# Position products in bf16, the router's tail at earlier units, and the first routed product ahead of the last shared down

## The chip, the core and the metric

The kernel runs on one core of a Trainium2 chip. The core has TensorE (PE, matrix products into PSUM), VectorE (DVE), ScalarE (ACT), GpSimd (POOL), SyncE (SP, which here only issues transfers) and 16 DMA engines. The metric is the device time of one execution in microseconds, as a median of several. Times inside the trace count from the start of its span.

## What is computed

A small vision tower over 16 images of 36 patches (T = 592 tokens of width 256, with a class token each): patch embedding, a quantised attention, a mixture of experts, two further attention layers and a last binary product. The change is in the mixture of experts. Cut to that:

```python
xt = layernorm(h).reshape(b * s, d)
probs = softmax(xt @ router_w + router_b)          # 8 experts
rw, ids = top_k(probs, 2)
rw = rw / (sum(rw) + 1e-20)
y = 0
for e in range(8):
    w_e = sum(where(ids == e, rw, 0))
    y = y + w_e * ((silu(xt @ gate_w[e]) * (xt @ up_w[e])) @ down_w[e])     # F = 688
y = y + (silu(xt @ sh_gate_w) * (xt @ sh_up_w)) @ sh_down_w                 # shared expert
```

## The kernel before

Each engine has its own instruction list, written out by hand; semaphores (`S("name")`) join them, and an engine does its list strictly in order. Tokens stand in TT = 5 tiles of 128. Every fp32 product of the experts is split into three: high by high, high by low and low by high parts (`split3`, lines 1540 to 1544), with ACT making the high parts and DVE (for activations) or POOL (for weights) the low ones.

**The shared expert** runs over all tokens. F is cut into FC = 6 chunks, the tokens into two halves, which gives NH = 12 units `u`. For each unit PE does `shared_gate_up` (12 products, 6 in the last chunk, whose gate and up share one weight tile). Then ACT does silu (L564), DVE the multiply in PSUM (L1029), ACT the high part `hsh` (L568) and DVE the low part `hsl` (L1034), which raises `hl`. PE's unit `u` waits for `hl` of unit `u-2`, as two sets of PSUM banks take turns. After each odd unit from 3 on PE does one `shared_down` of 15 products, and two more stand at the end, chunk 5 after the loop.

**The router.** DVE ranks the logits (`router_compare`, before unit 0) into `sel_e`, a 0/1 table of 5 tiles by 8 experts. After unit 1 PE sums it over tokens with a triangular table and with ones: that gives each token its position in its expert's rows (bank 7). DVE turns this into row numbers (`destinations`, after unit 1), and POOL scatters the tokens into `xg_d` with ten indirect transfers (L1287), then goes on with the low parts of the weights (L1250). SP reads each expert's rows back (`load_rows`, L400). The rest of the router's work on DVE is `router_probs` (8 instructions), `overflow` (2), `sources` (7, which makes the row numbers for collecting results near the end) and `weights_of_each` (5). The dictionary `steps` says after which unit each runs.

**The routed experts.** Each takes CAP = 256 rows. At unit NH-2 PE turns the rows of expert 0 (`turn(0)`), ACT and DVE split them (`gathered_hi`, `gathered_lo`, the latter raises `xgl`), and ACT converts two pieces of weights before it goes on to unit 11. Then for each of 48 chunks `g` PE does `gate_up` (12 or 6 products) and, two chunks behind, `down` (6). `gate_up` waits for `hl`, so that its PSUM bank (4 + g % 3) is free. After expert 0's first chunks DVE also adds the shared result to `h` (`add_shared`, L1008).

## Time and profile before

| | us |
|---|---|
| median of 3 executions | 360.13 (359.45 to 365.41) |
| profiled execution | 359.47 |
| its span in the trace | 357.7 |
| PE busy (matrix products) | 331.9, 93% |
| DVE busy | 226.1, 63% |
| ACT busy | 172.5, 48% |
| POOL busy | 135.1, 38% |

The span runs from the first to the last instruction; what the profiled execution's time has beyond it (1.8 us) lies around the program. PE's products are pipelined: a record of 0.28 us does not mean that the next starts 0.28 us later, so the spacing of starts is what one costs. An fp32 product has two records. Idle time of an engine matters only where another engine, or the end, waits for it.

### The profile page before, as it was taken

What the parts mean: (1) busy time and instruction counts of PE and PEld (TensorE: products, weight loads), DVE (VectorE), ACT (ScalarE), POOL (GpSimd) and SP (SyncE); (2) the same over time, 40 slices, a digit from 0 to 9 for tenths busy, and PEclk for the clock granted to TensorE, in tenths of its full rate; (3) what the DMA queues carried; (4) which work ended last, traced back from release to release, by engine and by line L of the source; (5) the groups of instructions that cost most, each with busy time, mean ns of one, the idle gap of its engine ahead of it and who ended that gap; (6) DMA issues with size and microseconds to landing.
All of it is one profiled execution on the core that took longest, in us unless ns stands there. A gap on an engine that the chain in (4) does not pass through costs nothing.

```text
span 357.7 us, 8402 instructions
## 1 busy us (share of the span) xinstructions
PE 331.9 (93%) x3520; PEld 276.8 (77%) x3522; DVE 226.1 (63%) x577; ACT 172.5 (48%) x370; POOL 135.1 (38%) x75
## 2 busy tenths in 40 slices
PE   7999999898999597999999999997989999898996
PEld 5785578775799496999989999997637776677864
DVE  1299889997864542645754554535864788656764
ACT  1205874365431133677476767633017781586600
POOL 5201049200427703778677777745710001000010
PEclk9999999899899988999999999999899999999998
DMA  7990005200202512366657666029000000000002
GB/s 268 407 389 11 2 4 166 90 4 1 79 36 101 165 67 88 104 204 194 222 164 235 220 200 197 32 80 303 28 2 0 2 4 3 0 3 2 4 2 68
DMA packets 16016, 37.09 MB, mean 104 GB/s; under 512 B 1930, under 2 KB 9729, under 8 KB 15976
## 3 DMA queue, kind: packets, MB, share of 16 engines
q1 hardware_dynamic: 14576, 33.68, 28.5%
q0 software_dynamic: 960, 2.43, 2.1%
q8 instruction: 29, 0.48, 0.5%
q10 hardware_dynamic: 440, 0.41, 0.4%
q14 instruction: 11, 0.09, 0.1%
HBM read 30.76 MB, written 5.75 MB: 102 GB/s over the span
## 4 chain that ended last, share of the span: by engine, by line
PE 60%; DVE 19%; ACT 10%; issue 6%; POOL 1%; DMA 1%; another core or an unknown queue 1%; POOLq 0%; ACTq 0%; DVEq 0%
PE ps L1542 9%; PE ps L1544 9%; PE ps L1543 8%; PE ps L1741 5%; PE ps L1751 3%; PE ps L1837 2%; DVE ps L1029 2%; PE ps L1813 2%; PE ps L1341 2%; PE ps L1874 2%; ACT w0h L540 2%; PE ps L1435 1%; ACT stage_l L474 1%; PE ps L1336 1%; PE ps L1846 1%
## 5 line engine op out<-in xcount | busy, mean ns | idle before, releaser
L1029 DVE TENSOR_TENSOR ps<-gact,ps 128x256 f32<-128x256 f32 (+3 forms) x60 | 26.2, 437 | 43.0 <-ACT gact L564 40.0
L1250 POOL TENSOR_TENSOR w0l<-raw,w0h 128x1536 fp32r<-128x1536 f32 (+1 forms) x12 | 39.9, 3326 | 29.4 <-ACT w0h L540 29.4
L1262 POOL TENSOR_TENSOR rstd<-vtmp,cst 128x3 f32<-128x3 f32 (+1 forms) x8 | 6.7, 838 | 116.0 <-DVE vtmp L738 63.4
L1250 POOL TENSOR_TENSOR w1l<-raw,w1h 128x1536 fp32r<-128x1536 f32 (+1 forms) x12 | 39.7, 3316 | 10.7 <-ACT w1h L540 9.8
L564 ACT ACTIVATE gact<-ps 128x256 f32<-128x256 f32 (+3 forms) x60 | 23.2, 386 | 28.9 <-PE ps L1544 24.2
L568 ACT ACTIVATE hrh<-ps 128x256 fp32r<-128x256 f32 (+1 forms) x48 | 18.4, 383 | 31.6 <-DVE ps L1029 30.6
L1034 DVE TENSOR_TENSOR hrl<-ps,hrh 128x256 fp32r<-128x256 f32 (+1 forms) x48 | 20.3, 423 | 18.4 <-ACT hrh L568 18.0
L1329 PE MATMUL ps<-cst 128*128 128x512 f32 x62 | 27.9, 595 | 0.0
L1542 PE MATMUL ps<-xg0h,w1h 128*128 128x256 f32 x88 | 26.5, 301 | 0.0
L1542 PE MATMUL ps<-xg1h,w0h 128*128 128x256 f32 x88 | 25.6, 291 | 0.0
L1543 PE MATMUL ps<-xg0l,w1h 128*128 128x256 f32 x88 | 25.6, 291 | 0.0
L1544 PE MATMUL ps<-xg0h,w1l 128*128 128x256 f32 x88 | 25.5, 290 | 0.0
L1543 PE MATMUL ps<-xg1l,w0h 128*128 128x256 f32 x88 | 24.9, 283 | 0.0
L1544 PE MATMUL ps<-xg1h,w0l 128*128 128x256 f32 x88 | 24.9, 283 | 0.0
L1329 PEld LDWEIGHTS ps<-cst 128*128 128x128 f32 x62 | 11.5, 190 | 11.8 <-issue 11.5
L1542 PE MATMUL ps<-xTh,w0h 128*128 128x296 f32 x44 | 14.9, 338 | 3.8 <-DVE hsl L1034 3.5
L540 ACT ACTIVATE w0h<-raw 128x768 fp32r<-128x768 f32 (+1 forms) x24 | 18.0, 801 | 0.0
L1542 PEld LDWEIGHTS ps<-xg0h,w1h 128*128 128x128 f32 x88 | 17.5, 199 | 0.5
L540 ACT ACTIVATE w1h<-raw 128x768 fp32r<-128x768 f32 (+1 forms) x24 | 17.8, 799 | 0.0
L1543 PEld LDWEIGHTS ps<-xg0l,w1h 128*128 128x128 f32 x88 | 17.7, 201 | 0.0
L1544 PEld LDWEIGHTS ps<-xg0h,w1l 128*128 128x128 f32 x88 | 17.6, 200 | 0.0
L1542 PEld LDWEIGHTS ps<-xg1h,w0h 128*128 128x128 f32 x88 | 16.8, 191 | 0.5
(302 smaller groups left out, 945.1 us busy)
## 6 DMA issues: line engine op xcount, KB each, us to landing
raw<-in_wexp SPq DMA_DIRECT2D x18, 768.0 KB, 4.3
raw<-in_wexp SPq DMA_DIRECT2D x9, 640.0 KB, 4.3
xg_d<-zero SPq DMA_DIRECT2D x8, 256.0 KB, 10.2
xgs<-xg_d SPq DMA_DIRECT2D x8, 256.0 KB, 4.5
stage_l<-in_xT SPq DMA_DIRECT2D x6, 320.0 KB, 4.8
yg_d<-y SPq DMA_DIRECT2D x7, 256.0 KB, 3.3
stage_l<-in_tokW SPq DMA_DIRECT2D x6, 128.0 KB, 5.1
wq_l<-in_wql SPq DMA_DIRECT2D x1, 640.0 KB
```

The lines of the kernel that those rows point to most:

```text
L540: A(wset[x % 2][0][:, o:o + n], raw[:, o:o + n], ACT.Copy).then_inc(S("w_hi"), 1)
L564: A(gact[i % 2][rows_of(c), 0:n], gate[:, 0:n], ACT.Silu).then_inc(S("silu"), 1)
L568: A(dst[rows_of(c)], product, ACT.Copy).then_inc(S("hh"), 1)
L1029: V.tensor_tensor(up, gact[i % 2][rows_of(c), 0:n], up, ALU.mult).then_inc(S("hm"), 1)
L1034: V.tensor_tensor(dst[r], product, hi[r].bitcast(F32), ALU.subtract).then_inc(S("hl"), 1)
L1250: nc.gpsimd.tensor_tensor(wset[x % 2][1][w], raw[w], wset[x % 2][0][w].bitcast(F32), ALU.subtract).then_inc(S("w_lo"), 1)
L1329: M(bank(b), ones, cst[:, 0:BK], start=True, stop=True)
L1542: M(dst, a[0], b[0], start=start, stop=False, skip_group_check=skip)
L1543: M(dst, a[0], b[1], start=False, stop=False, skip_group_check=skip)
L1544: return M(dst, a[1], b[0], start=False, stop=stop, skip_group_check=skip)
L1741: last = M(dst, w["wq"][:, k, q, :], xnT[:, k, hf * HT:(hf + 1) * HT], start=(k == 0), stop=(k == DC - 1))
L1751: M(bank(4 + u % 3)[:, 0:HT], mean16, unit(sqr, u), start=True, stop=True).then_inc(S("ms_mm"), 1)
```

## The change

Three things are changed.

1. `sel_e` becomes a bf16 table, and a new bf16 table `trib` holds the triangle and the ones (both exact). POOL fills it behind the load of the constants. The sums by tile and the totals are taken by one chain of products into 48 columns of bank 7, so that there are 6 bf16 products in place of 10 fp32 ones. The count on DVE goes to `key` first, and the total is read from columns 40 to 47.
2. `steps` on DVE: `router_probs` runs after unit 2 (before: 3), `overflow` and `sources` after unit 3 (5 and 6), `weights_of_each` after unit 4 (8). They issue no transfers.
3. On PE, `gate_up(0, 0)` stands ahead of the last `shared_down`. It waits for `hl` of NH-3 (unit 8, which last used its bank) and not for all units; chunks 1 and 2 still wait for NH.

```diff
--- before.py
+++ after.py
@@ -172,7 +172,8 @@
         le = sb("le", [P, TT, E])
         gt = sb("gt", [P, TT, E, E])
         eq = sb("eq", [P, TT, E, E])
-        sel_e = sb("sel_e", [P, TT, E])
+        sel_e = sb("sel_e", [P, TT, E], BF16)
+        trib = sb("trib", [P, 2, P], BF16)
         wts = sb("wts", [P, TT, E])
         wover = sb("wover", [P, E, TT])
         slot = sb("slot", [P, TT, E])
@@ -931,9 +932,9 @@
                 link(V.tensor_tensor(eq3, eq3, lt.rearrange("p e f -> p (e f)").unsqueeze(1).to_broadcast(
                     [P, TT, E * E]), ALU.mult))
                 link(V.tensor_tensor(gt3, gt3, eq3, ALU.add))
-                link(V.reduce_sum(sel_e[:, :, :], gt[:, :, :, :], AX_X))
+                link(V.reduce_sum(key[:, :, :], gt[:, :, :, :], AX_X))
                 valid = cst[:, C_VALID:C_VALID + TT].unsqueeze(2).to_broadcast(each)
-                V.scalar_tensor_tensor(sel_e[:, :, :], sel_e[:, :, :], 2.0, valid, ALU.is_lt,
+                V.scalar_tensor_tensor(sel_e[:, :, :], key[:, :, :], 2.0, valid, ALU.is_lt,
                                        ALU.mult).then_inc(S("sel"), 1)
 
             def destinations():
@@ -948,7 +949,7 @@
                 V.scalar_tensor_tensor(to_lo[:, :], both[:, :], 1.0, first[:, :], ALU.subtract,
                                        ALU.subtract).then_inc(S("to"), 1)
                 V.tensor_scalar(to_hi[:, :], first[:, :], 1.0, None, ALU.subtract).then_inc(S("to"), 1)
-                link(V.reduce_max(total[:, :], bank(7)[:, 64:64 + E], AX_X))
+                link(V.reduce_max(total[:, :], bank(7)[:, TT * E:(TT + 1) * E], AX_X))
                 V.tensor_scalar(over[:, :], total[:, :], float(CAP), None, ALU.is_gt).then_inc(S("over"), 1)
 
             def router_probs():
@@ -1052,11 +1053,11 @@
                 V.tensor_copy(y32[e % 2].rearrange("p s d -> p (s d)"), bank(DOWN[e])).then_inc(S("y_out"), 1)
 
             router_compare()
-            steps = {1: destinations, 3: router_probs, 5: overflow, 6: sources, 8: weights_of_each}
+            steps = {1: [destinations], 2: [router_probs], 3: [overflow, sources], 4: [weights_of_each]}
             for u in range(NH):
                 shared(u, u // 2, u % 2)
-                if u in steps:
-                    steps[u]()
+                for step in steps.get(u, ()):
+                    step()
                 if u == NH - 2:
                     gathered_lo(0)
             for e in range(E):
@@ -1242,6 +1243,8 @@
                 pool.wait_ge(S("wabs"), i + 1)
                 nc.gpsimd.tensor_tensor(x[:, 0, :], x[:, 0, :], x[:, 1, :], ALU.add).then_inc(S("folded"), 1)
             pool.wait_ge(S("d_tables"), 16)
+            nc.gpsimd.tensor_copy(trib[:, 0], cst[:, C_TRI:C_TRI + P]).then_inc(S("tri"), 1)
+            nc.gpsimd.memset(trib[:, 1], 1.0).then_inc(S("tri"), 1)
 
             def weights_lo(x, part):
                 o = WOFF[part]
@@ -1606,7 +1609,7 @@
                 if c == 0:
                     pe.wait_ge(S("xgl"), e + 1)
                     pe.wait_ge(S("w_lo"), 3 * e + 5)
-                pe.wait_ge(S("hl"), NH + g - 2 if g >= 3 else NH)
+                pe.wait_ge(S("hl"), NH + g - 2 if g >= 3 else NH if g >= 1 else NH - 3)
                 for part in parts_of(c):
                     for k in range(DC):
                         last = split3(bank(4 + g % 3)[:, part * CAP:(part + 1) * CAP],
@@ -1643,15 +1646,12 @@
 
                     pe.wait_ge(S("sel"), 1)
                     sel2 = sel_e[:, :, :].rearrange("p t e -> p (t e)")
-                    M(bank(7)[:, 0:TT * E], cst[:, C_TRI:C_TRI + P], sel2, start=True, stop=False,
-                      skip_group_check=True)
-                    for t in range(TT - 1):
-                        last = M(bank(7)[:, (t + 1) * E:TT * E].rearrange("p (t e) -> p t e", e=E), ones,
-                                 sel_e[:, t, :].unsqueeze(1).to_broadcast([P, TT - 1 - t, E]),
-                                 start=False, stop=(t == TT - 2), skip_group_check=True)
+                    pe.wait_ge(S("tri"), 2)
+                    M(bank(7)[:, 0:TT * E], trib[:, 0], sel2, start=True, stop=False, skip_group_check=True)
                     for t in range(TT):
-                        last = M(bank(7)[:, 64:64 + E], ones, sel_e[:, t, :], start=False, stop=(t == TT - 1),
-                                 skip_group_check=True)
+                        last = M(bank(7)[:, (t + 1) * E:(TT + 1) * E].rearrange("p (t e) -> p t e", e=E), trib[:, 1],
+                                 sel_e[:, t, :].unsqueeze(1).to_broadcast([P, TT - t, E]),
+                                 start=False, stop=(t == TT - 1), skip_group_check=True)
                     last.then_inc(S("pos_mm"), 1)
                 if u == NH - 2:
                     turn(0)
@@ -1659,10 +1659,12 @@
                     pe.wait_ge(S("lg_shift"), 1)
                 if u % 2 == 1 and u >= 3:
                     shared_down(u - 3, u // 2 - 1)
+            gate_up(0, 0)
             shared_down(NH - 2, FC - 1)
             for g in range(FC * E):
                 e, c = divmod(g, FC)
-                gate_up(e, c)
+                if g >= 1:
+                    gate_up(e, c)
                 if g >= 2:
                     down(g - 2)
                 if c == 2 and e + 1 < E:
```

## Rows read from the trace of the kernel before

**Rows 1.** Table of stretches: busy PE, PEld, DVE, ACT, POOL; clock, DMA, GB/s.

```profile
98.50:125.90 27.40, 22.71 (x164) 21.29 (x164) 15.45 (x46) 6.78 (x18) 16.14 (x12) 1.00 0.33 107
125.90:129.30 3.40, 3.40 (x17) 3.40 (x16) 1.47 (x7) 0.83 (x2) 0.00 (x0) 0.50 0.23 92
129.30:139.50 10.20, 7.79 (x62) 7.46 (x62) 3.40 (x7) 4.12 (x8) 3.45 (x1) 1.00 0.00 0
139.50:142.90 3.40, 3.40 (x19) 3.40 (x18) 0.47 (x2) 0.84 (x3) 0.00 (x0) 0.50 0.73 231
```

**Rows 2.** Waits from 100 to 140 us: total, times, longest.

```profile
ACT gact L564 <- PE ps L1544: 10.9, 5, 4.5
...
PE ps L1542 <- DVE hsl L1034: 5.9, 3, 3.0
```

**Rows 3.** Timeline of PE: start, us, line, operation, [idle before].

```profile
107.47 0.30 PE L1542 MATMUL ps<-xTh,w0h 128*128 128x296 f32 x1
...
110.78 0.28 PE L1542 MATMUL ps<-w0h,hsh 128*128 128x256 f32 x1
...
112.57 0.30 PE L1542 MATMUL ps<-xTh,w0h 128*128 128x296 f32 x1
...
120.59 0.40 PE L1542 MATMUL ps<-xTh,w0h 128*128 128x296 f32 x1 [0.45 <-DVE hsl L1034]
...
125.54 0.40 PE L1542 MATMUL ps<-xTh,w0h 128*128 128x296 f32 x1 [3.03 <-DVE hsl L1034]
...
130.59 0.30 PE L1542 MATMUL ps<-xTh,w0h 128*128 128x296 f32 x1
...
137.01 0.38 PE L1542 MATMUL ps<-w0h,hsh 64*128 64x256 f32 x1 [2.41 <-DVE hsl L1034]
...
139.00 0.39 PE L1542 MATMUL ps<-xg0h,w1h 128*128 128x256 f32 x1
...
141.33 0.41 PE L1542 MATMUL ps<-xg0h,w1h 128*128 128x256 f32 x1
...
143.46 0.28 PE L1542 MATMUL ps<-xg0h,w1h 128*128 128x256 f32 x1
```

**Rows 4.** Timeline of PE: bf16 transposes, position products, unit 2.

```profile
79.36 0.96 PE L1496 MATMUL ps<-identb,yqb 128*128 128x128 bf16 x14
...
100.14 0.31 PE L1646 MATMUL ps<-sel_e,cst 128*128 128x40 f32 x2
...
102.29 0.38 PE L1542 MATMUL ps<-xTh,w0h 128*128 128x296 f32 x1
```

**Rows 5.** Timeline of DVE in the shared expert.

```profile
100.59 0.47 DVE L1034 TENSOR_TENSOR hsl<-ps,hsh 128x296 fp32r<-128x296 f32 x1 [0.48 <-ACT hsh L568]
...
109.29 0.20 DVE L964 TENSOR_TENSOR wts<-le,lmx 128x40 f32<-128x40 f32 x1
...
120.45 2.55 DVE L978 TENSOR_TENSOR base<-sel_e,cst 128x40 f32<-128x40 f32 x1
...
124.07 0.46 DVE L1029 TENSOR_TENSOR ps<-gact,ps 128x296 f32<-128x296 f32 x1
```

**Rows 6.** Timeline of POOL in the shared expert.

```profile
109.36 0.96 POOL L1287 DMA_INDIRECT xg_d<-xn,to_lo  x1 [0.30 <-issue]
...
116.58 6.35 POOL L1250 TENSOR_TENSOR w1l<-raw,w1h 128x1280 fp32r<-128x1280 f32 x2
```

**Rows 7.** Timeline of ACT in the shared expert.

```profile
118.59 0.42 ACT L564 ACTIVATE gact<-ps 128x296 f32<-128x296 f32 x1 [4.47 <-PE ps L1544]
...
133.00 0.60 ACT L572 ACTIVATE xg0h<-ps 128x512 fp32r<-128x512 f32 x1
...
135.09 0.41 ACT L564 ACTIVATE gact<-ps 64x296 f32<-64x296 f32 x1
```

**Rows 8.** Row loads: issue of the first two, landing of all.

```profile
119.90 0.95 SPq L400 DMA_DIRECT2D xgs<-xg_d  x2
...
DMA to landing us min/median/max: 4.2/4.5/7.0
```

## The prediction

> **What bounds the kernel now.** I read the page first, then one table of stretches, then the waits and the chain of waits over the shared expert, and last the timeline of each engine there. TensorE (PE) is the busiest engine, and the table by stretch shows where it is not busy [rows 1]: in the 27.4 us from 98.50 it works 22.71, from 129.30 to 139.50 it works 7.79 of 10.2, while the routed experts that follow run without a gap worth the name. The last column but two is the granted clock: 1.00 (2.4 GHz) in most rows, but 0.50 (1.2 GHz) for 3.4 us from 125.90 and again from 139.50. Each of these two comes after a stretch in which PE stood still for 2.4 to 3.0 us. So the loss of this stage is idle time, and the slow clock behind it. The waits name two sources [rows 2]: ScalarE (ACT) waits 10.9 us for products of PE, the longest 4.5, and PE waits 5.9 us in three pieces for `hsl`, VectorE's (DVE's) last step of a unit.
>
> A unit is 12 products (6 in the last pair), a down is 15. From 107.47 to 110.78 PE runs two units: 1.655 us for one. From 110.78 to 112.57 it runs a down: 1.79 us [rows 3]. Everything below moves these blocks.
>
> **Part 1: position products.** Ten fp32 products, recorded as 20, hold PE from 100.14 to 102.29, 2.15 us [rows 4]. Six bf16 ones take their place. No row has a bf16 product of 8 to 40 columns; the nearest is the turning of `yqb` with 128 columns, 14 records in 0.96 us, of which the last takes about 0.22, so 0.74 / 13 = 0.057 us apart: 6 x 0.057 = 0.34 us. The other end is the old spacing, 2.15 / 20 = 0.11 us, so 0.65. I take 0.34: the weights are of the same type and size as in the bf16 row. Gross gain 1.8 us (1.5 at the other end). Unit 2 then waits for `hsl` of unit 0, which DVE begins at 100.59 and ends near 101.07 [rows 5], so it starts at 101.1 in place of 102.29 and the gain on PE is 1.2 us. The tensor engine page of the Trainium skill (TensorE: Matmul & The Clock Gate, Back-to-back issue gap) gives about 81 ns a product at 128 columns; by it the six take 0.49 us, and since unit 2 waits until 101.1 anyway the result is the same.
>
> DVE gains nothing from it. It is in unit 1 until 102.4 and begins the destinations then, as before; the scatter on GpSimd (POOL) starts when it did, 104.0. The two POOL instructions that build `trib` (128x128 and 128x128) stand behind the constants' load, where POOL idles for 12 us ahead of its first `rstd`; uncovered they would cost under 1 us. The wait for `tri` on PE is over 80 us old by then: nothing.
>
> **Part 2: router's tail earlier.** Before, DVE begins the sources step after unit 6, at 120.45. Its first instruction, which reads two SBUF tiles, takes 2.55 us where its like takes 0.20 (109.29) [rows 5]. POOL is in the low halves of the weights from 116.58 for 6.35 us, to 122.93, and DVE's instruction ends just after [rows 6]. Six more steps follow, and unit 7's multiply comes at 124.07. So PE, done with unit 8 at 122.25, starts unit 9 at 125.53. Moved to unit 3, the same seven steps run near 109 to 111, where POOL issues its scatter: `wts<-le,lmx` at 109.29 reads two SBUF tiles beside the issue at 109.36 and takes 0.20, and POOL's issue takes 0.96. So the block goes and 7 x 0.23 = 1.6 us of DVE work is paid elsewhere. The SBUF page of the Trainium skill (SBUF — State Buffer, Who interferes with whom) says that a VectorE instruction with two SBUF inputs and a GpSimd one that reads SBUF take one port in turns, whole instructions at a time; the 2.55 us row agrees.
>
> Where the work goes it delays. By unit: probs (8 steps, 1.85 us) after unit 2, overflow and sources (9 steps, 2.1) after unit 3, weights (5 steps, 1.1) after unit 4. I follow DVE, ACT and PE with 0.5 us per step of a unit: `hsl` of unit 3 comes at 108.7, PE (free at 107.9) waits 0.9; of unit 4 at 112.3, PE free at 112.1; of unit 5 at 114.85, PE free at 114.0. Of the 1.2 us of part 1 there is 0.4 left at unit 5 and nothing (-0.2) at unit 7. In this region the gain of part 1 pays for the steps of part 2.
>
> Then comes a stretch that I can't explain from code. ACT takes up unit 6 at 118.59 [rows 7], though PE, whose next unit the waits of DVE would let start at 114.6, had its last product out by 114.4: 4.2 us late (the 4.5 in rows 2 is this wait). PE itself falters from 116 to 118.5. It happens while POOL scatters or just behind, and ends 2 us after POOL has gone on to the weights at 116.58 [rows 6]. The scatter doesn't move, so I leave unit 6 at 118.59 and unit 8 at 120.59. From there: multiply of unit 7 at 120.55 (ACT has its silu at 120.35), `hsl` at 121.97, so unit 9 follows unit 8 at once: 120.59 + 1.655 + 0.03 = 122.27, against 125.53: **3.26 us**. With PE going on, the slow clock from 125.90 falls away: unit 9 and its down took 125.53 to 130.59 = 5.06 and take 1.655 + 1.79 = 3.45: **1.61 us**. Unit 10 starts at 125.72, 4.87 earlier. The rows of expert 0, loaded by two issues at 119.90 with at least 4.2 us to land [rows 8], are there from 124.1 on, the second set near 124.9, and `turn(0)` asks at 126.5: 1.6 us of slack.
>
> **Part 3: first routed product ahead of the last down.** Now PE idles 2.41 us before 137.01, since ACT puts `xg0h` (133.00) and two pieces of weights ahead of unit 11's silu (135.09) [rows 3, 7]. All of this comes 4.89 earlier: silu at 130.20, last down at 132.12. PE is done with the down before at 129.58. `xg0l` is ready at about 129.45, unit 8 is done long before, and parts 0 and 1 of the weights' low halves (`w_lo` of 5) are there once POOL's first piece after 116.58 is done. So `gate_up(0,0)`, 12 x 0.12 = 1.45 us, runs from 129.58 to 131.03 in the gap and delays nobody; PE then waits 1.1 us. The next block, `gate_up(0,1)`, starts at 132.12 + 1.93 = 134.05. Before, it started at 141.33 (139.00 and 2.33 at the low clock) [rows 3]. That is 7.28: of it 4.89 from above, 1.45 the reorder, 0.9 the clock. The rest of the second slow stretch, 141.33 to 142.9, falls too: the block after started at 143.46 and starts at 135.5. **Sum 7.96 us.**
>
> What comes behind: the weights of expert 1 (ACT at 128.7, POOL at 130.3) move with ACT, and all later loads wait for semaphores of these engines, so the shift is kept to the end. DVE meets `add_shared(0)` behind unit 12 and waits for the last down until 134.3; its next multiply is due at 135.7, so the cover is 1.0 us.
>
> The profiled execution took 359.47 us (span 357.7), 0.66 under the median of 360.13. 359.47 - 7.96 = 351.5, and I add 0.3, half of that offset, since the next median may lie above its profile too: **351.8 us**.
>
> **Rivals.** *The late signals go or shrink.* If unit 6 is taken up when PE is done with it (114.4), PE reaches unit 8 at 118.3: 2.3 us more, 349.5. For it: nothing but that no code asks for the delay. Against: the wait is in the rows, and the scatter beside it is unchanged.
>
> *The low clock stays once.* PE still idles 1.1 us before 132.12 and 0.45 at 120, and falters before. For it: PE isn't free of gaps. Against: in rows 3 it fell behind gaps of 2.4 and 3.0 us, and not behind the one at 120. One stretch of 3.4 us costs 1.5 to 1.6: 353.4.
>
> *The gain is given back behind.* ACT and POOL convert weights for the next experts; if part 0 or 1 of expert 1 is late, `gate_up(1,0)` waits; both engines are busy for most of the experts. Expert 1's part 1 would be ready at about 137.4, needed at 145: against it. If the down-stream kept 3 to 5 us: 355.8.
>
> *Slower.* The tail's 22 steps now run beside the scatter. If they hold up POOL's issue, the scatter, the weights behind it and SP's row loads (behind the weights' semaphore) are late together. Slack at `turn(0)` is 1.6 us, and it needs about 9.6 us of delay to undo the gain; 22 steps fully in the way are 22 x 0.23 = 5.1 us. The steps of the probs ran in that stretch before, and POOL's issues stayed 0.96 long [rows 6]. It decides only if each step costs POOL over twice its own length; at three times, 15.2 - 9.6 = 5.6 us over the time of before: 365. The page on SBUF (Trainium skill, SBUF — State Buffer, the "DVE blocks DMA" trap) says that a VectorE copy in a two-port mode shuts GpSimd out of writing descriptors; the moved steps would then stretch the scatter, and the rows of the probs show no such stretch.
>
> *It doesn't do what it says:* with PE late for other reasons the reorder buys nothing (1.45 less, 353.2); I count it with the clock's case.
>
> **How the numbers follow.** Forecast 0.50; late signals gone 0.15; low clock or reorder lost 0.20; given back 0.12; slower 0.03. The range takes the first three and the better half of the fourth: 348.9 to 355.1. A measurement of this kernel tells about 2% (7.2 us) from no change, so the line is 352.9. Under it lie the forecast with most of its spread and the better rival: 0.62. Between it and 367: 0.35. Slower: 0.03.
>
> **What would show it.** Position products: six records, about 0.35 us. Sources step: no instruction above 0.3 us. Unit 9 right behind unit 8, clock 1.00 from 98.5 to the end of the experts. `gate_up(0,0)` ahead of the last down with about 1 us of idle between. PE's `gate_up(0,2)` near 135.5. Wrong if ACT takes up units 5 and 6 at quite other times, if the granted clock falls at 129 to 140, or if PE shows waits in experts 0 to 2.

## The result, and the profile after

| | before | after |
|---|---|---|
| profiled execution | 359.47 us (span 357.7) | 347.98 us (span 346.1) |
| median, executions taken with the prediction | 362.97 (356.54 to 365.41, 10 executions) | 353.42 (350.05 to 363.27, 10) |
| median in the first comparison below | 360.09 (356.52 to 365.17, 23) | 352.80 (349.38 to 359.60, 6) |

The ratio after / before is 0.9821 (95% interval 0.9766 to 0.9876) in the executions taken with the prediction, and 0.9688 (0.9627 to 0.9749) in the comparison below. Ratios leave disturbed executions out and medians don't, so the two need not divide alike. Forecast were 351.8 us and a ratio of 0.977. The kernel is faster by 1.8% in one comparison and by 3.1% in the other: more than zero in both. The line of 2% that the prediction drew lies between them, so a gain of over 2% is not settled by the two together.

The two profiled executions lie 11.5 us apart, more than forecast. To see where, I take three marks in both traces: the start of unit 0, the first routed product (`ps<-xg0h,w1h`) and the first `down` of expert 0.

| | before | after | gain |
|---|---|---|---|
| unit 0 starts | 95.34 | 93.87 | 1.47 |
| unit 0 to first `down` | 49.55 | 41.71 | 7.84 |
| from there to the end of the span | 212.8 | 210.5 | 2.2 |

Only the middle row belongs to the change; the forecast for it was 7.96. The first row is luck of the execution, as the runs show. Of the last, 1.69 is a stretch at half clock that fell into the last products of before's profile (10.10 us from their start to the end of the span) and not into after's (8.41). In the other traces of the two kernels this last stretch takes 210.1 to 212.5, in no order by kernel. So times below are counted from unit 0's start, written u0.

The table of stretches of after, with the columns and bounds of [rows 1]:

```profile
95.10:98.50 3.40, 3.40 (x21) 3.36 (x19) 3.19 (x11) 1.68 (x2) 0.00 (x0) 0.75 0.52 204
98.50:125.90 27.40, 23.89 (x178) 22.58 (x177) 14.27 (x52) 7.91 (x20) 16.19 (x12) 1.00 0.36 116
125.90:129.30 3.40, 3.40 (x30) 3.40 (x30) 1.56 (x4) 2.89 (x5) 0.54 (x1) 1.00 0.02 7
129.30:139.50 10.20, 9.25 (x77) 8.92 (x76) 4.78 (x12) 5.83 (x13) 6.72 (x3) 1.00 0.51 155
```

From 98.5 on the granted clock is 1.00: both half-clock stretches of [rows 1] are gone, and between 129.3 and 139.5 PE works 9.25 us where it worked 7.79.

The timeline of PE in after, answering [rows 3] and [rows 4]:

```profile
98.54 0.19 PE L1650 MATMUL ps<-sel_e,trib 128*128 128x40 bf16 x1
98.58 0.27 PE L1652 MATMUL ps<-sel_e,trib 128*128 128x40 bf16 x5
99.67 0.40 PE L1545 MATMUL ps<-xTh,w0h 128*128 128x296 f32 x1 [0.82 <-DVE hsl L1035]
...
107.05 0.41 PE L1545 MATMUL ps<-xTh,w0h 128*128 128x296 f32 x1 [0.42 <-DVE hsl L1035]
...
112.73 0.41 PE L1545 MATMUL ps<-xTh,w0h 128*128 128x296 f32 x1 [0.34 <-DVE hsl L1035]
...
119.04 0.40 PE L1545 MATMUL ps<-xTh,w0h 128*128 128x296 f32 x1 [0.71 <-DVE hsl L1035]
...
128.07 0.30 PE L1545 MATMUL ps<-xg0h,w1h 128*128 128x256 f32 x1
...
130.63 0.38 PE L1545 MATMUL ps<-w0h,hsh 64*128 64x256 f32 x1 [0.95 <-DVE hsl L1035]
...
132.61 0.39 PE L1545 MATMUL ps<-xg0h,w1h 128*128 128x256 f32 x1
...
134.14 0.28 PE L1545 MATMUL ps<-xg0h,w1h 128*128 128x256 f32 x1
```

The six bf16 products take 0.31 us from the first start to the last end (forecast 0.34, before 2.15), and unit 2 then waits 0.82 for `hsl`. Unit 8 starts at 119.04, 25.17 behind u0, and was at 25.25 before. Unit 9 follows it without a wait; the 3.03 us of [rows 3] are gone. The first routed product stands in the gap ahead of the last down, and 0.95 us of idle are left there (forecast 1.1).

The timelines of DVE, ACT and POOL in after, answering [rows 5], [rows 6] and [rows 7]:

```profile
107.44 0.20 DVE L979 TENSOR_TENSOR base<-sel_e,cst 128x40 f32<-128x40 bf16 x1
...
109.61 0.41 ACT L565 ACTIVATE gact<-ps 128x296 f32<-128x296 f32 x1
...
117.11 0.42 ACT L565 ACTIVATE gact<-ps 128x296 f32<-128x296 f32 x1 [4.93 <-remote]
...
114.24 0.91 POOL L1290 DMA_INDIRECT xg_d<-xn,to_hi  x1 [0.30 <-issue]
115.18 6.36 POOL L1253 TENSOR_TENSOR w1l<-raw,w1h 128x1280 fp32r<-128x1280 f32 x2
```

The first instruction of the sources step takes 0.20 us and not 2.55. Unit 6 is taken up by ACT at u0 + 23.24 (before 23.25, the row at 118.59), so the long wait stayed where it was. But unit 5 is taken up at 109.61, u0 + 15.74, where before it was u0 + 17.41. That is new, and the prediction had no term for it.

### The profile page after: what moved, and what is told of

The parts are those of the page before. It is cut to its first block, busy times and chain, and to the rows that moved or that the text cites. A ratio compares the mean times of both kernels' runs of the same rounds, so it can differ in the third digit from the quotient of the medians.

```text
span 346.1 us, 8375 instructions
## 1 busy us (share of the span) xinstructions
PE 323.6 (94%) x3506; PEld 270.3 (78%) x3508; DVE 224.3 (65%) x577; ACT 173.0 (50%) x370; POOL 135.6 (39%) x77
## 4 chain that ended last, share of the span: by engine, by line
PE 55%; DVE 20%; ACT 11%; issue 6%; DMA 3%; POOL 2%; another core or an unknown queue 1%; POOLq 0%; ACTq 0%; DVEq 0%
PE ps L1545 7%; PE ps L1547 7%; PE ps L1546 7%; PE ps L1743 5%; PE ps L1753 3%; PE ps L1839 2%; DVE ps L1030 2%; PE ps L1815 2%; PE ps L1344 2%; ACT w0h L541 2%; DMA yrowhi<-yg_d,of_hi 2%; PE ps L1438 2%; PE ps L1332 2%; ACT stage_l L475 1%
## 5 line engine op out<-in xcount | busy, mean ns | idle before, releaser
L565 ACT ACTIVATE gact<-ps 128x256 f32<-128x256 f32 (+3 forms) x60 | 23.3, 388 | 20.3 <-PE ps L1547 13.6
L1035 DVE TENSOR_TENSOR hrl<-ps,hrh 128x256 fp32r<-128x256 f32 (+1 forms) x48 | 20.3, 423 | 18.5 <-ACT hrh L569 17.1
L1332 PE MATMUL ps<-cst 128*128 128x512 f32 x62 | 28.8, 611 | 0.0
L1545 PE MATMUL ps<-xg0h,w1h 128*128 128x256 f32 x88 | 25.7, 292 | 0.0
L1546 PE MATMUL ps<-xg0l,w1h 128*128 128x256 f32 x88 | 24.9, 283 | 0.0
L1332 PEld LDWEIGHTS ps<-cst 128*128 128x128 f32 x62 | 11.7, 194 | 11.8 <-issue 11.5
L541 ACT ACTIVATE w1h<-raw 128x768 fp32r<-128x768 f32 (+1 forms) x24 | 17.8, 799 | 0.0
L1155 DVE TENSOR_TENSOR stage_l1a<-ps,cst 128x296 f32<-128x296 f32 x20 | 9.3, 466 | 12.4 <-PE ps L1743 11.7
L1545 PEld LDWEIGHTS ps<-xg0h,w1h 128*128 128x128 f32 x88 | 16.8, 191 | 0.5
L1546 PEld LDWEIGHTS ps<-xg1l,w0h 128*128 128x128 f32 x88 | 16.9, 192 | 0.0
L1547 PEld LDWEIGHTS ps<-xg1h,w0l 128*128 128x128 f32 x88 | 16.9, 192 | 0.0
```

The lines of the kernel that those rows point to most:

```text
L541: A(wset[x % 2][0][:, o:o + n], raw[:, o:o + n], ACT.Copy).then_inc(S("w_hi"), 1)
L565: A(gact[i % 2][rows_of(c), 0:n], gate[:, 0:n], ACT.Silu).then_inc(S("silu"), 1)
L1035: V.tensor_tensor(dst[r], product, hi[r].bitcast(F32), ALU.subtract).then_inc(S("hl"), 1)
L1332: M(bank(b), ones, cst[:, 0:BK], start=True, stop=True)
L1545: M(dst, a[0], b[0], start=start, stop=False, skip_group_check=skip)
L1546: M(dst, a[0], b[1], start=False, stop=False, skip_group_check=skip)
```

## The experiments

"Held" below means: PE's last product of a unit has ended and ACT, with nothing else to do, takes the unit up a microsecond or more later.

### Each part alone

*p1_only* takes the diff's bf16 table and products alone, *p3_only* the reordering alone, and *p2_only* this, with the loop that runs the lists:

```diff
-            steps = {1: destinations, 3: router_probs, 5: overflow, 6: sources, 8: weights_of_each}
+            steps = {1: [destinations], 2: [router_probs], 3: [overflow, sources], 4: [weights_of_each]}
```

> The changed kernel, unaltered, for a second trace and a tighter ratio. My theory: in the shared expert the trace repeats itself within 0.3 us (unit 0 to the second block of expert 0 takes 38.7 us), and what differs from execution to execution lies outside, ahead of unit 0 or behind expert 0's first blocks; the time is 6 to 8 us under the kernel before. Rival: the shared expert itself varies, by the late signals beside the scatter, and the 7.9 us seen there in the one profile was a lucky one.

> Only part 1 (bf16 position products). My theory: unit 2 starts 1.2 us earlier and nothing is left of it by unit 9, because the stall beside the scatter and the sources step beside POOL's weights both end at times that part 1 doesn't move; same time as before within 0.5 us. Rival: the 1.8 us saved on PE are kept to the end, 1.2 to 1.8 us faster.

> Only part 2 (router's tail earlier). My theory: the 2.55 us instruction is 0.20 us, unit 9 starts at once behind unit 8, the low clock behind it is gone; units 4 to 7 start later than in the kernel before by up to 1.5 us, absorbed by the stall. 4.5 to 5 us faster up to unit 10. Rival: without part 1 the router's steps are late and push unit 6 and its followers past the stall: 2 to 3 us only.

> Only part 3 (first routed product ahead of the last down). My theory: the 2.4 us wait of PE before the last down holds 1.45 us of product, and the low clock at 139.5 goes with the gap: 2.3 to 3.0 us faster at expert 0's third block. Rival: the clock falls anyway, and only 1.45 us are won.

Then two pairs of parts, *p23* and *p12*:

> Parts 2 and 3 without part 1 (fp32 position products). Theory A: part 1 is worth nothing by itself, since the stall ends at the same time; the first down of expert 0 starts 41.7 us after unit 0, as with all three, and the time is the same as the changed kernel's. Theory B (from the run with part 2 alone, where unit 5 was taken up late and the clock fell once more): part 1's earlier units 2 to 5 keep a signal of an early unit out of the stall; without it PE waits for unit 5, and the low clock comes once: 1.5 to 4 us slower than all three.

> Parts 1 and 2 without the reorder. Theory A (additive): 2.3 us slower than all three, with 0.9 of it clock: PE waits about 2.4 us before the last down and the low clock follows. If the clock stays up here, only 1.45 us slower.

| | ratio to before | u0 to first routed product | u0 to first `down` |
|---|---|---|---|
| before | | 43.65 | 49.55 |
| p1_only | 0.9935 (0.9872 to 0.9999) | 45.27 | 51.94 |
| p2_only | 0.988 (0.9819 to 0.9941) | 40.85 | 46.77 |
| p3_only | 0.996 (0.9918 to 1.0002) | 39.17 | 48.19 |
| p23 | 0.9881 (0.9793 to 0.997) | 36.37 | 45.39 |
| p12 | 0.9895 (0.9853 to 0.9937) | 41.18 | 46.66 |
| after_again | 0.9688 (0.9627 to 0.9749) | 34.12 | 41.63 |

By the last column the reordering is worth 1.36 us on before and 1.38 on p2_only, against 1.45 forecast. Part 2 is worth 2.78 on before and 2.80 on p3_only, against 4.87 forecast (3.26 and 1.61). And part 1 is worth 3.76 on top of the other two (p23 to after_again), where the sum of the forecast had nothing for it. (p1_only and p12 are not to be subtracted from the others: their clock fell at another place, as comes out below.) So p2_only and p3_only came out by their rivals and p23 by theory B; p12, expected 2.3 us behind all three, lies 5.0 behind after_again. The parts don't add up: what part 2 was to bring comes only if part 1 is there. The trace of p2_only shows why, PE and ACT in time order:

```profile
107.01 0.42 ACT L564 ACTIVATE gact<-ps 128x296 f32<-128x296 f32 x1 [0.57 <-issue]
113.27 0.42 ACT L564 ACTIVATE gact<-ps 128x296 f32<-128x296 f32 x1 [3.66 <-PE ps L1544]
115.26 0.40 PE L1542 MATMUL ps<-xTh,w0h 128*128 128x296 f32 x1 [2.92 <-issue]
```

Unit 5's last product ends at u0 + 15.94 (108.90) and ACT takes the unit up at 113.27. (A releaser "issue" means that the view found no wait that ended there.) Unit 7, which needs `hsl` of unit 5, then leaves PE idle for 2.92 us, and the clock falls behind it (half clock from 116.8). p23 has the same row (2.94 us before unit 7 at 120.35). In after the same unit ends at u0 + 15.09 and is taken up in time.

### What holds the signals

*plain_scatter* is after with ten plain transfers in place of the indirect ones (the rows then lie in the wrong places):

```diff
-                            nc.gpsimd.indirect_dma_start(
-                                xg_d, bass.IndirectOffsetOnAxis(ap=to[0:m, t:t + 1], axis=0), xn[0:m, t, :],
-                                None).then_inc(S("d_sent"), 16)
+                            r0 = (2 * t + (to is to_hi)) * P + (0 if 2 * t + (to is to_hi) < 4 else T)
+                            nc.gpsimd.dma_start(xg_d[r0:r0 + m, :], xn[0:m, t, :]).then_inc(S("d_sent"), 16)
```

> The changed kernel with the ten indirect scatters replaced by ten plain transfers of the same tiles from the same queue, so the experts' rows are not the right ones (the result differs); all waits and all other work stay. My theory of the stall: PE's signals are late only while an indirect transfer is under way; then ACT takes up unit 6 about 0.3 us after PE's last product of it (near 19.3 us after unit 0's start, where it was 23.2), and the first routed product comes some 2 us earlier than in the changed kernel (34.1 to 34.2 us after unit 0's start). Rival: the late signals belong to any transfer that GpSimd issues, or to GpSimd's going over to the weights; then unit 6 is still taken up near 23 or at a fixed distance behind the last issue.

It gave 358.52 us, ratio 0.9906 (0.9833 to 0.998), and the first routed product only at u0 + 39.40: slower than after. Its timeline:

```profile
106.87 5.63 POOL L1291 DMA_DIRECT2D xg_d<-xn  x10 [9.01 <-DVE to_hi L951]
111.20 7.72 DVE L969 SCALAR_TENSOR_TENSOR wover<-slot,wts 128x40 f32<-128x40 f32 x1
112.52 6.31 POOL L1253 TENSOR_TENSOR w1l<-raw,w1h 128x1280 fp32r<-128x1280 f32 x2
121.97 0.62 PE L1544 MATMUL ps<-xTh,w0h 128*128 128x296 f32 x1 [6.95 <-DVE hsl L1035]
```

POOL is done with the ten issues after 5.63 us in place of 12.57 (102.58 to 115.15 in after) and begins on the weights at 112.52, while DVE is in the overflow step, whose first instruction reads two SBUF tiles. That one now ends at 118.92, just behind POOL's weights (118.83), after 7.72 us where it takes 0.22 in after. So the block that part 2 was to avoid came back, larger, at another instruction. Two other runs, p1_only and steps_u5 (below), have such a block too, first p1_only, then steps_u5:

```profile
114.97 7.03 DVE L969 SCALAR_TENSOR_TENSOR wover<-slot,wts 128x40 f32<-128x40 f32 x1
115.58 6.32 POOL L1253 TENSOR_TENSOR w1l<-raw,w1h 128x1280 fp32r<-128x1280 f32 x2
```

```profile
114.90 6.80 DVE L987 TENSOR_SCALAR of_lo<-both 128x5 int32<-128x5 f32 x1
115.36 6.31 POOL L1253 TENSOR_TENSOR w1l<-raw,w1h 128x1280 fp32r<-128x1280 f32 x2
```

Each ends within 0.1 us of the end of POOL's two pieces. So the tail's steps are blocked when they meet POOL in the weights. The Trainium skill (SBUF — State Buffer, Who interferes with whom) says that the two share a read port, which DVE's second SBUF input goes through, and that the port pair is locked by one of them; DVE's ends just behind POOL's agree in plain_scatter and p1_only. The blocked instruction of steps_u5 reads one tile only. Two things in these rows stay unexplained: DVE's instruction starts 0.46 to 1.32 us ahead of POOL's recorded start on the weights (POOL's recorded spans are rough), and it is held over both of POOL's instructions. The Trainium skill (SBUF — State Buffer, Who interferes with whom) also says that PE and ACT wait for nobody there, so by it the held signals of PE are something else.

The question of the run, whether the late signals need the indirect scatter, is not settled by it. Unit 5 ended at u0 + 15.04, when the plain issues were over (the last ended at 14.30), and that early an end is not held in after either (15.09). DVE's block then kept unit 6 from ending before 27.10. So no unit's signal fell into the stretch in which after's are held, and the theory and its rival stay open alike.

### Where the edge lies

*one_more_u5* and *one_more_u8* are after with one more fp32 product on PE, ahead of unit 5 or of unit 8:

```diff
+                if u == 5:
+                    pe.wait_ge(S("over"), 1)
+                    M(bank(7)[:, 0:256], ones, cst[:, 0:256], start=True, stop=True)
                 shared_gate_up(u, u // 2, u % 2)
```

> The changed kernel with one fp32 product of 256 columns (some 0.45 us at the high clock) put on PE ahead of unit 5's products. If the scatter holds back every signal of PE whose product ends later than about 15.3 us after unit 0's start (theory), unit 5, which ends at 15.1 in the changed kernel, now ends near 15.5, is taken up by ACT near 20.3 in place of 15.7, PE idles some 2.9 us before unit 7 and the low clock comes once: the first routed product at 36.5 to 37.5 behind unit 0's start in place of 34.1, so 2 to 4 us for one product of 0.45. If the hold-up goes by something else (rival), unit 5 is taken up at about 16.1 and the first routed product comes at 34.1 to 34.6.

> The control: the same product ahead of unit 8's, behind the stretch of the held signals. Theory: unit 5 is taken up at 15.7 as in the changed kernel and the product costs what it takes, 0.45 us or less (0 if PE would have waited there): first routed product at 34.1 to 34.6. Rival (any product more costs PE its clock or its order): 36 or later, as with the product ahead of unit 5.

The medians were 354.07 (ratio 0.9799, 0.9721 to 0.9877) and 352.17 (0.9801, 0.974 to 0.9861): no difference between the ratios. The trace of the first had unit 5 taken up at u0 + 22.26 and the first routed product at 39.21, as the theory wants; but its unit 5 ended at 16.33 and not at 15.5, since the clock had fallen in unit 2 besides. So it was repeated:

> The product added ahead of unit 5 once more, since in its first trace the clock had fallen in unit 2 besides. If it now falls with unit 0: unit 5 ends near 15.55, its signal comes at 17.3 to 17.5, unit 7 waits 0.9 to 1.5 us more, and as unit 6's signal is held to 23.2 anyway the first routed product comes at 34.1 to 34.6, against 39.2 in the first trace. If it falls in unit 2 again: 39 as before. Rival (the added product itself costs): 36 or later either way.

```profile
113.82 0.70 PE L1646 MATMUL ps<-cst 128*128 128x256 f32 x2 [0.41 <-DVE hsl L1035]
116.37 0.41 ACT L565 ACTIVATE gact<-ps 128x296 f32<-128x296 f32 x1
```

Now unit 5 ended at u0 + 15.46 and was taken up at 15.68, in time: the first routed product came at 34.16. My edge of 15.3 was wrong, and the product costs nothing. One_more_u8 gave 34.44 in its trace, as its theory has it. All traces with the indirect scatter, those of the next sections too, by the end of unit 5's last product (in us behind u0):

| trace | unit 5 ends | taken up |
|---|---|---|
| steps_u5_late_w | 14.36 | 14.40 |
| after, after_again, after_c, act_late_w, one_more_u8, fill_u2, fill_u2_late_w | 15.04 to 15.12 | 15.67 to 15.74 (behind ACT's own work) |
| one_more_u5_b | 15.46 | 15.68 |
| before, p3_only | 15.59, 15.65 | 17.41, 17.42 |
| p1_only, steps_u5 | 15.88, 15.89 | 18.85, 17.30 |
| after_b, p12 | 15.91, 15.92 | 22.38, 20.25 |
| p2_only, p23 | 15.94, 15.97 | 20.31, 20.36 |
| one_more_u5 | 16.33 | 22.26 |
| before_b | 18.41 | 23.34 |

The edge lies between 15.46 and 15.59, in all traces beside the sixth of ten scatter issues (u0 + 15.3, in before_b 15.7). A tenth of a microsecond in the end costs 1.7 in the taking up, and four tenths up to 6.7. But the hold does not follow the end in order: 15.89 was held to 17.30, 15.88 to 18.85, 15.91 to 22.38. Nor does it need an ACT that stands waiting when the signal comes: in after_b ACT was busy until 16.59, 0.68 us behind the end. That the signals are held by the scatter is not shown; it stands beside the hold in every one of these traces. Everything that ends behind the edge is held: unit 6, which ends at 17.8 or later, is taken up at 23.0 to 23.7 in all of them but before_b, where it ends only at 22.98.

*steps_u5* and *steps_u5_late_w* put the tail where DVE waits for the held unit 6 (`steps = {1: [destinations], 3: [router_probs], 5: [overflow, sources, weights_of_each]}`), the second with ACT's two pieces of weights moved behind unit 11 as well; *act_late_w* is after with that move alone:

```diff
                 if u == NH - 2:
                     gathered_hi(0)
+                if u == NH - 1:
                     weights_hi(2, 0)
                     weights_hi(2, 1)
```

> The changed kernel with the router's tail elsewhere: probs after unit 3 (as before), overflow, sources and weights all after unit 5, where DVE idles 4.9 us for the held signal of unit 6. Theory (only unit 5's end and the block of the port count): PE no longer waits for hsl before units 4 and 5 (0.4 us), unit 5's signal stays ahead of the cliff by more, and the tail ends before POOL starts on the weights at 21.2, so no block: first routed product at 33.7 to 34.2 behind unit 0's start, the same within 1% as the changed kernel. Rival (part 2 gains by being early): the tail after unit 5 delays unit 6's steps and gives 1 us or more back.

> The same placement, and ACT converts its two pieces of weights (1.5 us) behind unit 11's steps and not ahead of them. Theory: unit 11's silu comes 1.5 us sooner, the idle 0.95 us ahead of the last down goes, expert 0's second chunk starts up to 0.9 us sooner and nothing later waits for the weights: 0.5 to 1.4 us under the changed kernel in this stretch, the first down of expert 0 at 40.3 to 41.2. Rival (one of expert 0's or 1's weights is late): a wait of PE in the experts, no gain.

> The changed kernel, with ScalarE's two pieces of expert 1's weights moved from ahead of unit 11's silu to behind unit 11. PE's wait of 0.95 us before the last shared down should go: 0.9 us faster up to expert 0's second block, kept to the end. Rival: the low halves of these weights on GpSimd come 1 us later and expert 1's first block waits for them; then the same time.

Measured: steps_u5 357.94 (ratio 0.9869, 0.9762 to 0.9976), first routed product at 40.65; the expectation failed. Unit 5 ended at 15.89 there, was held to 17.30, and the tail slid into POOL's weights, as the row of 6.80 us above shows: unit 8 started only at 124.29, behind 3.81 us of idle. steps_u5_late_w: 353.68 (0.9794, 0.972 to 0.9868), 36.61, and the first `down` at 43.12 where 40.3 to 41.2 was expected: the clock fell at u0 + 23.9. act_late_w: 350.39 (0.9734, 0.9666 to 0.9802), 35.15 and first `down` at 41.67, no gain in its trace, as the clock fell there at u0 + 23.9 too. The gap ahead of the last down did close.

### Why executions of one kernel differ

> The changed kernel once more, for its trace. In the traces so far the half-clock stretch near unit 0 begins either with unit 0 (unit 2 then runs at full clock, unit 5 ends at 15.1 behind unit 0's start with the change) or 6.1 us behind it, in unit 2. Theory: an execution of the second sort has unit 5's end at 15.9 or later, its signal is held to 17.3 or later (20.2 or later if from 15.92 on), and the first routed product comes at 36 to 41 and not at 34.1, which is the spread of the executions from 348 to 355. If this one is of the first sort it gives 34.1 again. Rival: unit 5's pick-up and the first routed product don't go by where the clock fell.

> As the run before: one execution more of the changed kernel, 34.1 us from unit 0 to the first routed product if the clock falls with unit 0, 36 to 41 if it falls in unit 2.

Both are the changed kernel. after_c took 352.30 us and gave 34.13 us to the first routed product; after_b took 359.69 us and gave 39.29. Tables of stretches, first of after_c, then of after_b:

```profile
97.60:101.00 3.40, 3.40 (x15) 3.40 (x16) 3.07 (x14) 1.52 (x2) 0.06 (x1) 0.51 0.65 215
101.00:244.40 143.40, 135.60 (x1080) 131.05 (x1079) 76.72 (x188) 78.72 (x172) 95.56 (x43) 1.00 0.50 164
```

```profile
97.10:101.50 4.40, 3.46 (x24) 3.22 (x24) 4.04 (x16) 1.94 (x3) 0.00 (x0) 1.00 0.55 179
103.10:106.50 3.40, 3.40 (x15) 3.40 (x15) 1.94 (x12) 0.83 (x2) 0.77 (x1) 0.50 0.02 5
120.20:123.60 3.40, 2.16 (x9) 2.16 (x10) 1.55 (x4) 1.14 (x3) 3.40 (x2) 0.50 0.40 92
140.60:144.00 3.40, 3.40 (x18) 3.18 (x17) 0.42 (x1) 0.40 (x1) 2.91 (x1) 0.51 0.70 224
```

In after_c the half clock falls on units 0 and 1, where PE would wait for the router's ranking anyway, and then not again for 143 us. In after_b units 0 and 1 run at full clock, PE stands still twice, and the clock falls in unit 2. The timeline of after_b:

```profile
101.51 0.19 PE L1650 MATMUL ps<-sel_e,trib 128*128 128x40 bf16 x1 [0.95 <-DVE sel_e L937]
102.84 0.41 PE L1545 MATMUL ps<-xTh,w0h 128*128 128x296 f32 x1 [1.02 <-DVE hsl L1035]
119.45 0.42 ACT L565 ACTIVATE gact<-ps 128x296 f32<-128x296 f32 x1 [5.79 <-remote]
121.44 0.62 PE L1545 MATMUL ps<-xTh,w0h 128*128 128x296 f32 x1 [3.73 <-DVE hsl L1035]
```

Unit 5 then ends at u0 + 15.91, past the edge, is held to 22.38, PE idles 3.73 us, and the clock falls twice more: 5.2 us at the first routed product, 6.6 at the first `down` (48.26). The Trainium skill (TensorE: Matmul & The Clock Gate, Part 1) says that the same kernel shows a different number of slow products from execution to execution; these two traces agree, with one half-clock stretch in this stage in after_c and three in after_b.

Which sort an execution is shows ahead of unit 0. In all seven traces with units 0 and 1 at full clock a half-clock stretch of 3.4 us had begun 14.3 to 14.5 us ahead of unit 0, in the attention; of the other thirteen only after has one near there, 14.2 us ahead. What sets that one is open.

*fill_u2* fills the two idle pieces around the position products:

```diff
                 if u == 1:
+                    M(bank(2)[:, 0:256], ones, cst[:, 0:256], start=True, stop=True)
                     pe.wait_ge(S("sel"), 1)
...
                     last.then_inc(S("pos_mm"), 1)
+                    M(bank(2)[:, 0:256], ones, cst[:, 0:256], start=True, stop=True)
```

> The changed kernel with two filler products (fp32, 256 columns, 0.43 us each) where PE idles around the position products, one ahead of them and one behind, so that PE stands still for 0.3 to 0.6 us at a time and not for 1.0 twice. Theory (the clock falls in unit 2 where PE idled ahead of it): no execution has a half-clock stretch in unit 2, the first routed product is at 34.1 to 34.6 in the trace, and the median of the executions is 350 to 352, 1 to 3 us under the changed kernel's 353. Rival (where the clock falls is not set by this idle): a stretch in unit 2 comes as often, the median stays 353 to 354.

It gave 352.92 us (346.66 to 357.55), ratio 0.9756 (0.9618 to 0.9894): the median did not move from 353. Its trace is one in which units 0 and 1 ran at full clock, as in after_b, and the clock did not fall. The table of the whole stage, then PE's timeline:

```profile
99.10:140.00 40.90, 36.29 (x266) 33.99 (x267) 22.17 (x75) 15.56 (x34) 21.64 (x14) 1.00 0.33 108
```

```profile
103.56 0.19 PE L1650 MATMUL ps<-sel_e,trib 128*128 128x40 bf16 x1 [0.52 <-DVE sel_e L937]
104.89 0.41 PE L1545 MATMUL ps<-xTh,w0h 128*128 128x296 f32 x1 [0.49 <-DVE hsl L1035]
```

Six other traces (p1_only, p12, one_more_u5, steps_u5, after_b, before_b below) had units 0 and 1 at full clock with waits of 0.9 to 1.0 us behind them, and in all six the clock fell 6.0 to 6.2 us behind u0. That this one did not speaks for the filler, but it is one trace, and the median does not show it. The first routed product came at 34.11; yet the profiled execution took 353.03, since unit 0 had started only at 99.12.

That start is the rest of the spread. Over the 20 traces of before, of after and of their variants unit 0 starts anywhere from 92.96 (p2_only) to 100.72 us (steps_u5_late_w), ahead of every product that the change touches. Part of it is set at the very start, part in the attention ahead. First after, then act_late_w:

```profile
13.45 0.26 PE L1353 MATMUL ps<-u2t_s 32*32 32x32 f32 x8
...
77.06 0.95 PE L1499 MATMUL ps<-identb,yqb 128*128 128x128 bf16 x14
```

```profile
16.80 0.26 PE L1354 MATMUL ps<-u2t_s 32*32 32x32 f32 x8
...
84.55 0.96 PE L1500 MATMUL ps<-identb,yqb 128*128 128x128 bf16 x14
```

3.35 us lie ahead of the first row and 4.1 between the two. With the second part goes the length of a half-clock stretch that begins 62.9 to 68.8 us into the span. Where it lasts 3.4 or 6.8 us, unit 0 starts at 92.96 to 96.94 (11 traces); where 10.2, at 97.07 to 99.30 (6); where 13.7, at 100.55 to 100.72 (3). What sets this length, and the 3.35 us, stays open.

### Before once more, and a faster version

> The kernel before once more, for its trace. In it unit 5 ends at 15.59 and is late anyway. If the clock falls with unit 0 again: 43.6 us from unit 0 to the first routed product as in its first trace. If it falls in unit 2: unit 5 ends near 15.9, and the first routed product comes at 45 to 49 (theory: later by what a signal held past 18 costs unit 7). Unit 0's own start is expected anywhere from 93 to 101, as in the other traces, since the loads ahead of it land when they do.

> Candidate for a version faster than both: the changed kernel with the two filler products around the position products and with ACT's two pieces of weights behind unit 11's steps. Theory: the clock doesn't fall in unit 2, so unit 5's signal is always in time, and the idle ahead of the last down shrinks from 0.95 to nothing: first down of expert 0 at 40.3 to 41.5 behind unit 0's start in place of 41.7; executions 347 to 354 with a median of 350 to 351.5. Rival: the clock falls at about 24 behind unit 0's start, as in two of two traces with the weights moved, which gives 1 us or more back, and the median is 352 to 354.

before_b (360.86 us) was of the second sort, half clock from u0 + 6.0: first routed product at 45.06, first `down` at 51.79. So the fall of the clock in unit 2 costs before 2.2 us and the changed kernel 6.6 (one_more_u5, with its first `down` at 48.20, agrees). Like with like, the change is worth 7.84 us (41.71 for 49.55) where the clock falls at unit 0, and 3.5 (48.26 for 51.79) where it falls in unit 2. The second figure is one pair of traces, and the length of the hold decides it: p12, of the second sort too, had unit 5 end at 15.92 as in after_b (15.91), but it was held to 20.25 and not to 22.38, and the first `down` came at 46.66 even without part 3. p1_only was also of the second sort: 51.94 beside 51.79, one trace each, and its ratio of 0.9935 reaches to 0.9999, so part 1 alone shows next to nothing.

*fill_u2_late_w* has the filler and ACT's later weights: median 349.82 (343.77 to 352.91), ratio 0.9679 (0.9589 to 0.9768), the lowest median and the lowest single execution of all. First routed product at 34.08, first `down` at 40.59, 1.04 earlier than after_again; no half clock in its stage after unit 0, so the fall at u0 + 23.9 does not go with ACT's order. It beats before. Over after_again it is ahead by 3 us in the medians, on other chips, and its interval overlaps that of after_again (0.9627 to 0.9749): likely better, not shown.

## Why the prediction was right, and where it was wrong

**The steps that failed.** First, part 1 stood in the sum at nothing: its gain was followed to "nothing (-0.2) at unit 7". It measured 3.76 us on top of the other two parts, since it decides whether unit 5's signal is held. Second, the price of the rival "the low clock stays once": 1.6 us, measured 6.6. Third, the path from the stage's sum to the time. "359.47 - 7.96 = 351.5" leaves everything outside the stage as it was in one profile, with 0.3 for the rest; in the profile of after that rest was 3.7 us shorter (1.47 ahead of unit 0, 2.2 behind the first `down`), and at 347.98 it lies under the range of 348.9 to 355.1. The median, 353.42, lies over the forecast of 351.8 and over the line of 352.9, under which 0.62 was laid.

**What bounds the stage: right.** Idle time of PE and the half clock behind it. Both stretches of [rows 1] went, and 7.84 us came for 7.96 forecast (first routed product at 34.20, 34.12 and 34.13 in after, after_again and after_c). That the sum came out so close is in part luck: it holds in the executions in which unit 5 ends ahead of an edge that the prediction did not know, by 0.4 to 0.5 us.

**Part 1: wrong in its worth.** The size was right (0.31 us for 0.34). "In this region the gain of part 1 pays for the steps of part 2" followed PE only to where unit 6 is held. It missed that unit 5's end moves past or ahead of an edge: by 0.5 us at unit 5 (15.59 to 15.09), and by 0.9 with part 2 in (15.97 to 15.10). Without it part 2 leaves unit 5 held to 20.3. So part 1 decides 3.76 us of the sum and looks like nothing alone.

**Part 2: right in mechanism, wrong in its independence.** The block of 2.55 us beside POOL's weights went, and it came back as 7.72, 7.03 and 6.80 us where other steps of the tail met these weights. Unit 9 follows unit 8 as forecast (4.87 of gain to there and the clock), but only with part 1; alone it brought 2.8.

**The late signals: half right.** I left unit 6 at its place and unit 8 at its place, and both stayed to 0.1 us of u0. But I took the lateness as one fixed point, and it is an edge with holds of 1.4 to 6.5 us behind it. "Wrong if ACT takes up units 5 and 6 at quite other times" named the test and gave it no price. What holds the signals stays open.

**Part 3: right in size,** 1.36 and 1.38 us for 1.45; the idle left is 0.95 for 1.1. The clock of 0.9 that the sum adds here did not come with part 3 alone (in p3_only the clock fell at u0 + 44.3, in p23 at 41.0); it came with all three.

**Rivals.** "The low clock stays once", at 1.5 to 1.6 us, was the case that happened in some executions, and its price was mis-sized: 6.6 us, since a fall in unit 2 also pushes unit 5 over the edge. I had looked for it behind the idle times of before's trace and not at unit 2, where before's one trace showed none. Given back behind: no; from the first `down` to expert 1 it is 6.91 us in each trace. The late signals gone: no. The tail in POOL's way: no; POOL's issues stayed at 0.91 to 0.99 behind the first, which takes 1.24 in both kernels.

**The median.** Of the eight traces that have all three parts in their place (after, after_again, after_b, after_c, both one_more_u5, one_more_u8, act_late_w) two had the clock fall in unit 2. An estimate from that, a rough one with two such traces: 0.75 x 7.84 + 0.25 x 3.5 = 6.8 us; measured 1.8% of 360, 6.4 us, and 3.1%, 11 us. I gave the profiled execution's offset to the median 0.3 us; executions of either kernel spread over 10 us, with unit 0's start alone over 7.8 us, so three executions of before and one profile were a thin base. The 1.6 us by which 353.42 lies over 351.8 is well inside that; by the same estimate the second sort of execution takes 0.25 x (7.84 - 3.5) = 1.1 of the gain.

## What to carry to other kernels

Price an edit in the trace, but ask of each signal near a stall how far it is from it: a part that is worth nothing alone can be what carries another part's gain, so test the parts in pairs and not only alone. Where executions differ, compare from a mark inside the trace (here unit 0) and like with like in where the clock fell, before reading a difference of totals. A short filler product on an engine that would idle anyway cost nothing here (first routed product at 34.11 and 34.12 with and without) and may keep its clock. And before a control is read, look whether the event in question falls into it at all.

## What was not expected of the hardware

- While POOL issues indirect transfers, PE's signals reach ACT late, from a point on: ends at 15.46 us behind u0 pass, from 15.59 on they are held 1.4 to 6.5 us. Whether it takes the indirect kind is open, as in the run with plain transfers no unit ended in that stretch. The rows of the longest such waits name "remote" as the releaser. The mechanism behind it stays open.
- A half-clock stretch that is hidden in one place costs 6.6 us in another, in the same kernel. Which of the two comes differs from execution to execution, and goes with a half-clock stretch 14 us earlier.
- VectorE instructions of 0.2 us took 6.80 to 7.72 us when they met POOL's weights, and began 0.46 to 1.32 us ahead of them in the record.
